# First attention's values made token-major in one burst and kept in DRAM

### Which function is being tuned?

```python
q = (x @ wq).reshape(B, T, H, HD).transpose(0, 2, 1, 3)       # H 32, HD 128
k = (x @ wk).reshape(B, T, KV, HD).transpose(0, 2, 1, 3)      # KV 8
v = (x @ wv).reshape(B, T, KV, HD).transpose(0, 2, 1, 3)
q = q * cos + _rotate_half(q) * sin
k = k * cos + _rotate_half(k) * sin
k, v = jnp.repeat(k, rep, axis=1), jnp.repeat(v, rep, axis=1)
scores = jnp.einsum('bhtd,bhsd->bhts', q, k) * (1.0 / np.sqrt(HD))
att = jax.nn.softmax(jnp.where(mask, scores, -jnp.inf), axis=-1)
out = jnp.einsum('bhts,bhsd->bhtd', att, v)
return out.transpose(0, 2, 1, 3).reshape(B, T, H * HD) @ wo
```

### What was edited?

The first attention's values for four groups at once are computed with tokens on the partitions, in 16 units (`xval`) of one sequence each, between layer 0's end and the first tiles of layer 1. They are kept in DRAM with the cross attention's, and read back half a group at a time; ScalarE and GpSimd split what was read. Value tiles and their turns are gone, a group has 10 tiles in place of 12, and the tiles are spread anew over the steps. The units for the cross attention are reordered (second values before the third and fourth key), and so are the weights.

```diff
-UNITS = [("val", 0, b) for b in range(B)] + [("key", g, half) for g in range(HB) for half in range(2)]\
-    + [("val", 1, b) for b in range(B)] + [("key", g, half) for g in range(HB, GROUPS) for half in range(2)]
-LATE = 3 * B
+UNITS = [("val", 0, b) for b in range(B)] + [("key", g, half) for g in range(2) for half in range(2)]\
+    + [("val", 1, b) for b in range(B)] + [("key", g, half) for g in range(2, HB) for half in range(2)]\
+    + [("xval", q, b) for q in range(QUADS) for b in range(B)]\
+    + [("key", g, half) for g in range(HB, GROUPS) for half in range(2)]
+X_UNITS, LATE = 3 * B, 5 * B
...
-ATTN_STEPS = [([3, 4], []), ([5], []), ([], [(0, 0), (1, 0)]), ([], [(2, 0)]), ([], [(3, 0), (4, 0)]), ([], [(5, 0)]),
-              ([], [(0, 1), (1, 1)]), ([], [(2, 1)])]
+ATTN_STEPS = [([2, 3], []), ([4], []), ([], [(0, 0), (1, 0)]), ([], [(2, 0)]), ([], [(3, 0)]), ([], [(4, 0)]),
+              ([], [(0, 1)]), ([], [(1, 1)])]
...
-    order += [key(0), key(1), w(0), w(1), key(2), w(2), key(3), w(3), ("tile", 0, L0_B)]
-    order += [("val", 1, c) for c in range(NC)]
-    order += [("tile", SLOT_ATTN, k) for k in range(NT)] + [("out", SLOT_ATTN, k) for k in range(NO)]
-    order += [("tile", SLOT_ATTN + 1, 0)]
+    order += [key(0), key(1)] + vals(1) + [w(k) for k in range(NO)] + [("tile", 0, L0_B), key(2), key(3)]
+    order += vals(2) + vals(3) + [("tile", SLOT_ATTN, k) for k in range(REP + 1)]
+    order += [("out", SLOT_ATTN, k) for k in range(NO)] + [("tile", SLOT_ATTN + 1, 0)]
...
@@ u_pe
             else:
-                pe.wait_ge(c_low, part + 1)
+                if kind == "xval":
+                    pe.wait_ge(xt_lo, TURNS[attn.k] + max(part + 1, u - X_UNITS + 3 if u < X_UNITS + 2 else 0))
+                else:
+                    pe.wait_ge(c_low, part + 1)
                 cols = slice(part * P, (part + 1) * P)
+                sh, sl = (xTh, xTl) if kind == "xval" else (cTh, cTl)
                 for c in range(NC):
-                    wh, wl = home(("val", n, c))
-                    mm = mm3(pe, u_bank(u), cTh[:, c, cols], cTl[:, c, cols], wh, wl, c == 0, c == NC - 1)
+                    wh, wl = home(u_weights(u)[c])
+                    mm = mm3(pe, u_bank(u), sh[:, c, cols], sl[:, c, cols], wh, wl, c == 0, c == NC - 1)
...
@@ pe_ahead, first attention
-            for t in range(NT):
+            u_pe(pe, X_UNITS)
+            u_pe(pe, X_UNITS + 1)
+            turn_pe(pe, G.k, 4)
+            turn_pe(pe, G.k, 5)
+            u_pe(pe, X_UNITS + 2)
+            u_pe(pe, X_UNITS + 3)
+            turn_pe(pe, G.k, 6)
+            turn_pe(pe, G.k, 7)
+            for u in range(X_UNITS + 4, LATE):
+                u_pe(pe, u)
+            for t in range(REP + 1):
                 pe_tile(pe, G, (0, t, 0))
-                for b in TURNS_AFTER.get(t, ()):
-                    turn_pe(pe, G.k, b)
             pe_scores(pe, G, 0)
             pe_scores(pe, G, 1)
-            pe_turn_v(pe, 0, 0)
-            for t in range(3):
+            for t in range(2):
                 pe_tile(pe, G, (0, t, 1))
...
@@ pe_steps
-                if not G.cross and b == HB - 1:
-                    pe_turn_v(pe, g, 1)
-                if not G.cross and b == B - 1 and not last:
-                    pe_turn_v(pe, g + 1, 0)
...
@@ dve_ahead, first attention
-            for t in range(NT):
-                if t == 2:
-                    norm_apply(dve, 2, 1)
+            norm_apply(dve, 2, 1)
+            for b in range(HB, B):
+                turn_dve(dve, G.k, b)
+            for t in range(REP + 1):
                 dve_rope(dve, G, (0, t, 0))
-                for b in TURNS_AFTER.get(t, ()):
-                    turn_dve(dve, G.k, b)
...
@@ act_steps (pool_steps: pool_split_loaded_v under the same two conditions)
-                if G.cross and b == 1:
-                    act_split_loaded_v(act, g, 1)
-                if G.cross and b == 5 and not last:
-                    act_split_loaded_v(act, g + 1, 0)
+                if b == 1:
+                    act_split_loaded_v(act, G, g, 1)
+                if b == 5 and not last:
+                    act_split_loaded_v(act, G, g + 1, 0)
...
@@ sp_steps
+                if not (G.cross and g == GROUPS - 1) and b in (HB - 2, B - 2):
+                    half = b // HB
+                    if nxt < GROUPS:
+                        sp_keys(sp, nxt, half)
+                        sp_vals(sp, xattn, nxt, half)
+                    else:
+                        sp_vals(sp, attn, g + 1, half)
```

More of the change, by code:

```diff
@@ L84, in chunks_at @@
         ahead = tiles(s + 1, [0]) if b == B - 1 and s + 1 < SLOT_XATTN else []
-        return tiles(s, {0: [1, 2], 1: [3], 2: [4], 3: [5]}.get(b, [])) + outs(s, [b - HB] if b >= HB else []) + ahead
+        return tiles(s, [b + 1] if b < REP else []) + outs(s, [b - HB] if b >= HB else []) + ahead
     if s == SLOT_XATTN:
@@ L102, in chunk_order, with vals @@
     order = [("tile", 0, k) for k in range(L0_B)] + [("val", 0, c) for c in range(NC)]
-    order += [key(0), key(1), w(0), w(1), key(2), w(2), key(3), w(3), ("tile", 0, L0_B)]
-    order += [("val", 1, c) for c in range(NC)]
-    order += [("tile", SLOT_ATTN, k) for k in range(NT)] + [("out", SLOT_ATTN, k) for k in range(NO)]
-    order += [("tile", SLOT_ATTN + 1, 0)]
+    def vals(q):
+        return [("val", q, c) for c in range(NC)]
+    order += [key(0), key(1)] + vals(1) + [w(k) for k in range(NO)] + [("tile", 0, L0_B), key(2), key(3)]
+    order += vals(2) + vals(3) + [("tile", SLOT_ATTN, k) for k in range(REP + 1)]
+    order += [("out", SLOT_ATTN, k) for k in range(NO)] + [("tile", SLOT_ATTN + 1, 0)]
     for s in range(SLOT_ATTN, SLOT_MOE):
@@ L174, in build @@
         k_kept = nc.dram_tensor("k_kept", [GROUPS, P, TOK], F32).ap()
-        v_kept = nc.dram_tensor("v_kept", [QUADS, P, B, D], F32).ap()
+        v_kept = nc.dram_tensor("v_kept", [2 * QUADS, P, B, D], F32).ap()
         ps = stack.enter_context(nc.psum_tensor("ps", [P, 8, D], F32))
@@ L239, in home @@
             if kind == "val":
-                return wouth[:, 1, k * D:(k + 1) * D], woutl[:, 1, k * D:(k + 1) * D]
+                n = 0 if s == 2 * QUADS - 1 else 1
+                return wouth[:, n, k * D:(k + 1) * D], woutl[:, n, k * D:(k + 1) * D]
             if kind == "out":
@@ L245, in home @@
                 if s - SLOT_XATTN >= HB:
-                    t = REP + (s - SLOT_XATTN) % 2
+                    t = REP + 1 - (s - SLOT_XATTN) % 2
                     c = slice(t * D, (t + 1) * D)
@@ L578, in u_weights @@
                 return [("tile", SLOT_XATTN + n, K_TILE)]
-            return [("val", n, c) for c in range(NC)]
+            return [("val", n + (QUADS if kind == "xval" else 0), c) for c in range(NC)]
         def u_bank(u):
@@ L635, in u_act @@
             elif u >= LATE:
-                act.wait_ge(attn.roped, len(attn.rope_place))
+                act.wait_ge(attn.roped, len(attn.every))
             elif u >= STAGES:
@@ L648, in u_keep @@
             sp.wait_ge(u_staged, u + 1)
-            dst = k_kept[n, :, part * HALF:(part + 1) * HALF] if kind == "key" else v_kept[n, :, part, :]
+            if kind == "key":
+                dst = k_kept[n, :, part * HALF:(part + 1) * HALF]
+            else:
+                dst = v_kept[n + (QUADS if kind == "xval" else 0), :, part, :]
             kept = u_kept[u % STAGES] if u < LATE else u_late_kept[(u - LATE) % LATE_STAGES]
@@ L667, in __init__ @@
                 self.q_ready = sem(name + "_q_ready") if cross else None
-                self.vt = None if cross else sem(name + "_vt")
                 self.turned = sem(name + "_turned")
@@ L678, in tiles_ahead @@
                     return [(0, h, 0) for h in range(REP)] + [(0, 0, 1), (0, 1, 1)]
-                return [(0, t, 0) for t in range(NT)] + [(0, t, 1) for t in range(3)]
+                return [(0, t, 0) for t in range(REP + 1)] + [(0, t, 1) for t in range(2)]
             def tiles_at(self, g, b):
@@ L695, in number_tiles @@
                 self.place = {tile: j for j, tile in enumerate(every)}
-                turned = [tile for tile in every if not self.is_value(tile)]
-                self.rope_place = {tile: r for r, tile in enumerate(turned)}
-                self.value_place = {tile: v for v, tile in enumerate(t for t in every if self.is_value(t))}
                 self.every = every
-            def is_value(self, tile):
-                return not self.cross and tile[1] == V_TILE
             def evacuated(self, tile):
@@ L707, in evacuated @@
                     return self.q_ready, self.place[tile] + 1
-                if self.is_value(tile):
-                    return self.vt, self.value_place[tile] + 1
-                return self.rope_m, self.rope_place[tile] + 1
+                return self.rope_m, self.place[tile] + 1
             def in_place(self, tile):
@@ L715, in in_place @@
                     return self.q_ready, self.place[tile] + 1
```

(205 more changed lines are left out.)

### Where does the old version spend its time?

One profiled execution on the slowest core, in us unless ns is written; L12 is line 12 of the kernel. 1 busy time (PEld: TensorE's weight loads), 2 busy tenths in 40 slices (PEclk: granted clock), 3 DMA queues, 4 the chain that ended last, 5 costly groups with the idle time before them and its releaser, 6 DMA issues.

```text
span 1358.6 us, 18510 instructions
## 1 busy us (share of the span) xinstructions
PE 1321.1 (97%) x6768; PEld 1105.1 (81%) x6768; DVE 758.2 (56%) x1438; ACT 594.5 (44%) x1744; POOL 539.1 (40%) x458
## 2 busy tenths in 40 slices
PE   7998999999999999999999999999999999999897
PEld 6876677888888888888888878888888888888776
DVE  4345248766676667666767653444443434444756
ACT  6445222443434334443443535555555455555510
POOL 4522325544444544444544444333333333333400
PEclk9999899999999999999999999999999999999999
DMA  6132121111011101111101221111111111111001
GB/s 222 57 107 85 39 75 47 44 40 39 25 47 32 48 24 47 32 47 32 47 24 32 93 78 55 51 51 55 48 49 53 64 53 55 48 55 47 24 1 62
DMA packets 45689, 72.43 MB, mean 53 GB/s; under 512 B 4512, under 2 KB 12960, under 8 KB 45600
## 3 DMA queue, kind: packets, MB, share of 16 engines
q1 hardware_dynamic: 45456, 70.98, 16.9%
q10 hardware_dynamic: 144, 0.26, 0.1%
HBM read 60.74 MB, written 10.49 MB: 52 GB/s over the span
## 4 chain that ended last, share of the span: by engine, by line
PE 93%; DVE 4%; ACT 2%; issue 1%; DMA 0%; POOL 0%; SPq 0%; DVEq 0%; ACTq 0%; POOLq 0%
PE ps L281 15%; PE ps L283 15%; PE ps L282 15%; PE ps L288 11%; PE ps L295 11%; PE ps L289 11%; PE ps L789 8%; PE ps L765 4%; PE ps L327 1%; PE ps L1354 1%; DVE xTl L336 1%; PE ps L1454 1%; DVE x L400 0%; ACT prob L921 0%; DMA qT<-in_ctx 0%
## 5 line engine op out<-in xcount | busy, mean ns | idle before, releaser
L281 PE MATMUL ps<-xTh,wtl 128*128 128x512 f32 x680 | 278.0, 409 | 6.2 <-DVE xTl L336 4.3
L283 PE MATMUL ps<-xTh,wth 128*128 128x512 f32 x680 | 267.2, 393 | 0.0
L282 PE MATMUL ps<-xTl,wth 128*128 128x512 f32 x680 | 266.1, 391 | 0.0
L1072 DVE TENSOR_TENSOR x<-ps,x 128x512 f32<-128x512 f32 x128 | 88.5, 691 | 295.1 <-PE ps L295 295.1
L288 PE MATMUL ps<-wouth,OTh 128*128 128x512 f32 x528 | 206.3, 391 | 3.9 <-DVE x L1072 2.0
L289 PE MATMUL ps<-woutl,OTh 128*128 128x512 f32 x528 | 205.5, 389 | 0.0
L1168 POOL TENSOR_TENSOR prob<-prob,rsum 128x512 f32<-128x512 f32 x128 | 133.3, 1042 | 181.0 <-DVE rsum L1090 181.0
L271 POOL TENSOR_TENSOR wtl<-raw,wth 128x512 fp32r<-128x512 f32 x95 | 121.8, 1286 | 116.4 <-ACT wth L264 116.4
L921 ACT ACTIVATE prob<-sm,nbias 128x128 f32<-128x128 f32 x256 | 99.8, 391 | 144.4 <-DVE nbias L1086 144.4
L281 PEld LDWEIGHTS ps<-xTh,wtl 128*128 128x128 f32 x680 | 127.3, 187 | 31.9 <-issue 6.9
L283 PEld LDWEIGHTS ps<-xTh,wth 128*128 128x128 f32 x680 | 126.8, 186 | 30.2
(11 more groups left out here) (194 smaller groups left out, 2172.4 us busy)
## 6 DMA issues: line engine op xcount, KB each, us to landing
raw<-in_w_tile SPq DMA_DIRECT2D x99, 256.0 KB, 2.6
raw<-in_w_out SPq DMA_DIRECT2D x72, 256.0 KB, 2.6
v_kept<-qT SPq DMA_DIRECT2D x16, 256.0 KB, 2.0
KT<-k_kept SPq DMA_DIRECT2D x16, 256.0 KB, 3.2
VT<-v_kept SPq DMA_DIRECT2D x16, 256.0 KB, 3.8
qT<-in_ctx SPq DMA_DIRECT2D x8, 256.0 KB, 5.9
x<-in_x SPq DMA_DIRECT2D x8, 256.0 KB, 6.0
raw<-in_w_val SPq DMA_DIRECT2D x8, 256.0 KB, 2.8
```

The source lines that it names most:

```text
L281: pe.matmul(o, wl, xh, start=first, stop=False)
L282: pe.matmul(o, wh, xl, start=False, stop=False)
L283: return pe.matmul(o, wh, xh, start=False, stop=last)
L1072: dve.tensor_tensor(x[:, b, :], pY, x[:, b, :], ALU.add).then_inc(G.y_added, 1)
```

### How fast was the old version?

| | us |
|---|---|
| median of 3 runs | 1358.37 (1357.35 to 1361.88) |
| profiled execution | 1360.42 |
| its span | 1358.6 |
| TensorE matmuls busy | 1321.1 (97%) |
| VectorE busy | 758.2 (56%) |
| ScalarE busy | 594.5 (44%) |
| GpSimd busy | 539.1 (40%) |
| chain that ended last | TensorE 93%, VectorE 4%, ScalarE 2% |

### What was predicted before the run?

TensorE was taken to bound the kernel, busy 558.00 of 558.00 us from 222 to 780 us. The terms -6.4 - 2 + 1 + 1.5 = -6 gave 1352 us, expected between 1345 and 1357.5 us.

### Did it help?

Faster: a run takes 0.65% less time than it did.

| | before | after |
|---|---|---|
| median, us | 1357.86 (4 runs, 1355.9 to 1361.88) | 1349.71 (4 runs, 1349.44 to 1351.18) |
| ratio, 95% interval | 1 | 0.9935 (0.992 to 0.9949) |
| span of the profiled execution, us | 1358.6 | 1349.4 |

The change made the kernel 8.15 us faster (0.65%).

What follows compares the result with a forecast made beforehand.

Steps and rivals of the forecast that it cites:

- The turns: On TensorE, 16 turns of value tiles go outright, some 0.4 us each with the change of operands: 6.4 us less.
- The wait for the split weights: TensorE's 2.7 us wait for the low part of the second values' weights should largely go, being split earlier: 2 us less.
- Ahead of the first attention: 2.0 us rotation wait and 1.7 us of clock vanish; about 3.5 us idle for last query tile comes: +1 us.
- Fifteen places: Within the groups, 3.5 us of rotation and sum must fit behind about 3.8 us of work; 0.1 us each: +1.5 us.
- the forecast's way to 1363 us: VectorE, held up by GpSimd's added value splits, hands last query tiles over 0.8 us late at 15 places: 12 us on top.

### Why was the prediction right, and where it was off?

The prediction said 1352 us, 6 us less than before; measured were 1349.71 us, 8.15 us less. The main cause is that **TensorE, which is busy without a gap all through the first attention, no longer turns the value tiles: with 16 turns put back alone, unused by anyone, the changed kernel took 1356.64 in place of 1349.4 us, 7.2 us more.** The second is that one wait of 2.7 us in layer 0 shrank to 0.8 us because the second values' weights are now split earlier, and with it went a stretch at half clock behind it: with a wait of that length put back alone the kernel took 1354.59 us, 5.2 us more. With both put back it took 1360.7 us, about as much as the kernel before on the same chip (1360.03 us). The value products only moved: 14 tiles of 12 matmuls left the groups' steps and as many units and tiles were added ahead of them. The round trip through DRAM and GpSimd's 16 more splits appear in no wait of TensorE. Two new waits of TensorE, 3.62 and 0.57 us for a last query tile, are listed under GpSimd, which adds the tile up; but GpSimd itself had stood idle just before, 0.23 and 2.10 us, until VectorE had rotated the tile.

Step by step:

- *The turns, 6.4 us at 0.4 us each.* Right; they cost 7.2 us, 0.45 us each.
- *The wait for the split weights, 2 us.* The mechanism was right, the size was not: this is the term that was mis-sized. It was read as its listed wait alone, but it weighs 5.2 us by the medians. The listed wait is 1.9 us of this. The clock, which from 142 to 150 us was 0.65 before and 1.00 after the change, makes 2.6 us more, by a run in which it fell behind the same wait against one in which it did not. The last 0.7 us is not located; the six runs with the wait lie between 1350.24 and 1356.1 us. The prediction counted the clock for the other wait, ahead of the first attention, and left it out here.
- *Ahead of the first attention, +1 us in all: one wait and its slow clock go, another comes.* Right. The wait of 2.0 us for the rotation's products went; the scores' wait for the last query tile came, at 3.62 us (forecast 3.5), and the clock behind it was 0.81 from 251 to 260 us. From the start of this work (198.17 us before, 192.01 after) to the first turn of probabilities it took 32.95 us before and 71.81 after; less 14 more tiles or units of 2.72 us that is 0.8 us longer, or 1.2 us if the one turn that left this stretch is not counted here. The new idle stretch can be shortened: with one tile moved into it the kernel took 1347.48 us, 1.9 us less. That is not the 4 us of wait and clock together, because 1.2 us reappeared at the next step of the softmax; and of the 3.0 us that the trace gained there, 1.6 us went again in a fall of the clock near its end, which one of the changed kernel's two traces has too and the other has not.
- *Fifteen places where the last query tile has only 3.8 us of other work to hide behind, +1.5 us.* Only one of them shows, with 0.57 us. The slack of about 0.3 us that was read from one step was enough elsewhere. So the forecast's way to 1363 us (1364 by its own 1352 + 12), with VectorE late at each of them, did not open.

With the measured terms the sum is -7.2 - 5.2 + 1.2 + 0.6 = -10.6 us. The gain was 8.15 us in the first measurement and 9.8 us beside the experiments (1359.22 to 1349.4 us); what is left is inside the spread of the runs. By the same terms the kernel with turns and wait put back should be 1.8 us slower than the kernel before. It was 0.7 us slower, between 0.3 us faster and 2.9 us slower, so a further gain of the change of up to some 2 us is not excluded. That the time came out within 2.3 us of the forecast is in part luck: the wait was put 3 us too low, and the measured gain fell short of its own terms.

### What carries over to other kernels?

When one engine is busy without a gap, count only its own instructions: a cheap layout turn on it was paid in full here, and a product that comes out in the needed layout with the same number of matmuls saved it, though GpSimd and the DMA queues did more. Price a wait of a busy TensorE by its listed length plus what the granted clock does behind it; here that more than doubled it. Work that is drawn together into a burst can leave a hole behind it, if its old place covered someone's latency, as it did here ahead of the first scores (3.62 us idle): look for what used to stand between a producer's last tile and its first reader.

### What did the hardware show unexpectedly?

The fall of the clock is not a fixed result of a wait. Behind the same idle time of 2.05 us ahead of the linear mix, the mean clock from 84 to 120 us was 0.95 or 0.96 in four of seven traces (before, the changed kernel again, the wait back, both back) and 1.00 in three. Behind a 2.70 us wait ahead of the unit where the second values' weights were once awaited, it stayed at 1.00 in one trace and fell to the half level in the other (0.63 against 0.39 us a matmul as listed). Behind the 3.62 us ahead of the first scores it fell in four traces of five, where the 16 scores are listed with 3.33 to 3.63 us, and stayed up in the fifth, where they took 2.02 us. A single trace therefore cannot price such a wait; times of several runs, with their mean clocks, can, and two traces that differ only in the fall give its cost: 2.6 us behind the 2.70 us wait. The Trainium skill, TensorE: Matmul & The Clock Gate (Part 1: The HAM clock gate), states two levels, 1.2 and 2.4 GHz. The traces agree, with starts 0.43 or 0.23 us apart. The same section of the Trainium skill calls the number of slow matmuls at a kernel's start "run-variable". The traces show it behind waits too, with 12 slow matmuls in one trace where another of the same wait has none.
